# Norm turns, logits and router steps placed at other points of a fused attention and mixture kernel

### What is the reference?

```python
x = x + _L0_attn_ref(_layernorm(x), Wq, Wk, Wv)              # 16 heads of 8, one key and value head
x = x + _L0_ffn_ref(_layernorm(x), router_w, router_b, gate_w, up_w, down_w)
x = x + _L1_attn_ref(_layernorm(x), ...)                     # Taylor features, causal
x = x + _L1_ffn_ref(_layernorm(x), ...)

def _L0_ffn_ref(x, ...):                                     # 8 experts, top 2
    logits = einsum('bsd,ed->bse', x, router_w) + router_b
    probs = softmax(logits)
    top_p, top_i = top_k(probs, 2)
    top_p = top_p / sum(top_p)
    combine = einsum('bsk,bske->bse', top_p, one_hot(top_i))
    h = silu(x @ gate_w[e]) * (x @ up_w[e])
    return einsum('ebsd,bse->bsd', h @ down_w[e], combine)
```

### What does the change do?

In the first attention the two norm turns of the first half and its two groups of logits become ring tasks of units 11 to 14, read by VectorE; statistics, root and normalising go one unit earlier, the bias is added per group, and the counts go from unit 15 to key tile 5 of unit 14. In the mixture the first tile's turn stands ahead of the attention's last outputs, and the fourth norm turn, the second half's logits and router steps go between the first tiles. The second half's gates go from behind the mixture to pair 0 of the second attention.

```diff
--- before.py
+++ after.py
@@ -219,6 +219,7 @@
         self.rows, self.ahead_rows = sb("slot_rows", [P, SLOT_TILES]), sb("ahead_rows", [P, EXPERTS, EXPERTS])
         self.before, self.every = sb("before16", [P, P], BF16), sb("every16", [P, P], BF16)
         self.s_loaded = sem("s_router")
+        self.s_biased = sem("s_r_biased")
         self.s_rank, self.s_logit, self.s_shift, self.s_prob, self.s_route = (
             sem(f"s_r_{n}") for n in ("rank", "logit", "shift", "prob", "chain"))
         self.s_chosen, self.s_counts, self.s_spot, self.s_owner = (
@@ -288,15 +289,20 @@
         small["sel1"], small["sel2"] = self.sel[:, 0, s, :], self.sel[:, 1, s, :]
         return small, {n: t[:, s] for n, t in self.narrow.items()}, wide, per_tile
 
-    def vector_first(self, dve, part, bank):
+    def vector_bias(self, dve, part, c, bank):
+
+        first = TPC * (c - self.PARTS[part][0])
+        tiles = self.small["logit"][:, TPC * c:TPC * (c + 1), :]
+        dve.wait_ge(self.s_logit, c + 1)
+        dve.wait_ge(self.s_rank, 2 * EXPERTS + 3)
+        self.nc.vector.tensor_tensor(tiles, bank[:, EXPERTS * first:EXPERTS * (first + TPC)].rearrange("p (t e) -> p t e", t=TPC),
+                                     self.bias[:].unsqueeze(1).to_broadcast([P, TPC, EXPERTS]), ALU.add).then_inc(self.s_biased, 1)
+
+    def vector_first(self, dve, part):
 
         v = self.nc.vector
         small, narrow, wide, per_tile = self.views(part)
-        count = DISPATCH_TILES
-        dve.wait_ge(self.s_logit, self.PARTS[part][-1] + 1)
-        dve.wait_ge(self.s_rank, 2 * EXPERTS + 3)
-        self.chained(dve, v.tensor_tensor(small["logit"], bank[:, 0:count * EXPERTS].rearrange("p (t e) -> p t e", t=count),
-                                          per_tile(self.bias), ALU.add))
+        dve.wait_ge(self.s_biased, self.PARTS[part][-1] + 1)
         self.chained(dve, v.tensor_reduce(narrow["max"], small["logit"], axis=AX.X, op=ALU.max))
         self.chained(dve, v.tensor_tensor(small["mark"], small["logit"], wide("max"), ALU.is_equal))
         self.chained(dve, v.tensor_tensor(small["mark"], small["mark"], per_tile(self.rank), ALU.mult))
@@ -762,24 +768,29 @@
     EARLY = 8
     FIRST_HEADS = (0, 2, 1, 3)
     ITEM_HEADS = (2, 0, 3, 1)
-    NEXT_STATISTICS, NEXT_RSTD, NEXT_NORMALISE = {9: 0, 10: 1}, 11, {11: 0, 12: 1}
-    NEXT_TURN, NEXT_LOGITS, NEXT_COUNTS, NEXT_EXP = 4, {5: 0, 6: 1}, 0, 0
+    NEXT_STATISTICS, NEXT_RSTD, NEXT_NORMALISE = {8: 0, 9: 1}, 10, {10: 0, 11: 1}
+    NEXT_COUNTS, NEXT_EXP = 5, 0
     THIRD_RSTD, THIRD_TURN = 4, 7
     FIRST_LOAD = 2
     next_logits = pair_banks[1][:, 1, :]
     NORM_UNIT = {0: 2, 1: 3}
     MIDDLE = {0: ("query", 1), 1: ("turn", 2), 2: ("turn", 3), 3: ("query", 2), 4: ("key", 2), 5: ("key", 3),
-              6: ("value", 1), 7: ("query", 3)}
+              6: ("value", 1), 7: ("query", 3), 11: ("next_turn", 0), 12: ("next_turn", 1), 13: ("logits", 0), 14: ("logits", 1)}
+    LAST_TASK_AT = 1
     COPY_UNIT = {1: 1, 4: 2, 8: 3}
 
     TASK_AT, NEG_AT, OUTPUT_AFTER = 4, 6, 5
 
 
     score_banks = (banks[0], banks[1], banks[3])
+    def task_at(u):
+
+        return LAST_TASK_AT if u == UNITS - 2 else TASK_AT
+
     ring = []
     for u in range(UNITS):
         for kt in range(KT):
-            if kt == TASK_AT and u in MIDDLE:
+            if u in MIDDLE and kt == task_at(u):
                 ring.append(("task", u))
             if kt == NEG_AT and u + 1 < UNITS:
                 ring.append(("negated", u + 1))
@@ -897,6 +908,10 @@
                 pe.wait_ge(s_qcopy, n)
             elif name == "turn":
                 pe.wait_ge(norm.done, n + 1)
+            elif name == "next_turn":
+                pe.wait_ge(next_norm.done, n + 1)
+            elif name == "logits":
+                pe.wait_ge(router.s_biased, n + 1)
             elif name == "key":
                 pe.wait_ge(s_kcopy, n - 1)
             else:
@@ -910,6 +925,10 @@
                 project_q(n, bank)
             elif name == "turn":
                 norm.tensor(pe, n, [bank, bank])
+            elif name == "next_turn":
+                next_norm.tensor(pe, n, [bank, bank])
+            elif name == "logits":
+                router.tensor(pe, 0, n, bank)
             elif name == "key":
                 project_k(n, bank)
             else:
@@ -962,9 +981,8 @@
                 scores(u, kt, 1)
                 part_of_maximum(kt, 1)
                 part_of_values(kt, 0)
-                if u == UNITS - 2 and kt in NEXT_LOGITS:
-                    router.tensor(pe, 0, NEXT_LOGITS[kt], next_logits)
-                if last and kt == NEXT_COUNTS:
+                if u == UNITS - 2 and kt == NEXT_COUNTS:
+                    pe.wait_ge(s_red, turn_of_maximum(MAXES * UNITS - 1) + 1)
                     router.tensor_counts(pe, 0, next_logits)
                 scores(u, kt, 2)
                 part_of_maximum(kt, 2)
@@ -974,10 +992,6 @@
                 if 2 * kt + 1 == OUTPUT_AFTER and u:
                     outputs(u - 1)
 
-                if u == UNITS - 2 and kt == NEXT_TURN:
-                    pe.wait_ge(s_red, turn_of_maximum(MAXES * UNITS - 1) + 1)
-                    for c in range(2):
-                        next_norm.tensor(pe, c, norm_banks)
                 if last and kt == THIRD_TURN:
                     pe.wait_ge(s_red, turn_of_output(UNITS - 2) + 1)
                     next_norm.tensor(pe, 2, [pair_banks[0][:, 1, :], None])
@@ -1099,7 +1113,7 @@
         def unit(u):
             last = u == UNITS - 1
             for kt in range(KT):
-                if kt == TASK_AT and u in MIDDLE:
+                if u in MIDDLE and kt == task_at(u) and MIDDLE[u][0] not in ("next_turn", "logits"):
                     perform(u)
                 if kt == NEG_AT and not last:
                     negated(u + 1, ring_bank("negated", u + 1))
@@ -1211,6 +1225,12 @@
                     next_norm.statistics(dve, NEXT_STATISTICS[u])
                 if k == OUTPUT_AFTER and u:
                     divide(u - 1)
+                if u in MIDDLE and k == 2 * task_at(u) - 1:
+                    name, c = MIDDLE[u]
+                    if name == "next_turn":
+                        next_norm.vector_copy(dve, c, [ring_bank("task", u)] * 2)
+                    if name == "logits":
+                        router.vector_bias(dve, 0, c, ring_bank("task", u))
 
         for c in range(2):
             dve.wait_ge(s_x[c], 16)
@@ -1232,9 +1252,7 @@
             reduce(n)
         for u in range(UNITS - 1):
             step(u)
-        for c in range(2):
-            next_norm.vector_copy(dve, c, norm_banks)
-        router.vector_first(dve, 0, next_logits)
+        router.vector_first(dve, 0)
         router.vector_second(dve, 0)
         router.vector_shift(dve, 0)
         router.vector_starts(dve, 0, next_logits)
@@ -1442,7 +1460,7 @@
     COPY_AFTER = SLOT_TILES + 17
     OWNERS = 4
 
-    COUNTS, SPOTS, OWNED = 1, 1, 3
+    TURN3, LOGITS, FIRST, SECOND, COUNTS, STARTS, SPOTS, OWNED = 0, 1, 1, 2, 3, 3, 4, 6
 
     ADDS = {6: 0, 8: 1, 9: 2, 10: 3, 13: 4, 14: 5, 15: 6, 16: 7}
     STATISTICS, ROOTS, NORMALISE, TURN = {11: 0, 17: 1}, {12: 0, 18: 1}, {13: 0, 19: 1}, {14: 0, 20: 1}
@@ -1520,6 +1538,7 @@
                 pe.wait_ge(values.s_vcopy, n - 1)
             values.tensor(pe, n, VALUE_BANKS[n % 2])
 
+        turn(0)
         last_outputs(pe)
         pe.wait_ge(weights.s_loaded, 48 * EXPERTS)
         def load_owners(h, first):
@@ -1530,12 +1549,8 @@
                 skip_runtime_bounds_check_because="an owner counts the true ones of seven comparisons")
             return list(values_of)
 
-        router.tensor(pe, 1, 2, route_bank)
-        norm.tensor(pe, 3, spare_banks)
-        router.tensor(pe, 1, 3, route_bank)
         owners = load_owners(0, 0)
-        for n in range(2):
-            turn(n)
+        turn(1)
         for n in range(2 * S):
             h, s = divmod(n, S)
             if s % OWNERS == OWNERS - 2 and len(owners) < S * (h + 1):
@@ -1543,6 +1558,8 @@
             if n == S - 1:
                 owners += load_owners(1, 0)
             gate_up(n, owners[n])
+            if n == 0:
+                router.tensor(pe, 1, 2, route_bank)
             if n == COUNTS:
                 router.tensor_counts(pe, 1, route_bank)
             if n >= 2:
@@ -1551,6 +1568,10 @@
                 turn(n + 2)
             if n:
                 turn_hidden(n - 1)
+            if n == TURN3:
+                norm.tensor(pe, 3, spare_banks)
+            if n == LOGITS:
+                router.tensor(pe, 1, 3, route_bank)
             if h:
                 if s in TURN:
                     next_norm.tensor(pe, TURN[s], spare_banks)
@@ -1620,22 +1641,30 @@
             nc.vector.tensor_tensor(hidden[:, n % 2, :], silu[:, n % 2, :], gate_up_banks[n % 2][:, DFF0:2 * DFF0],
                                     ALU.mult).then_inc(s_prod, 1)
 
+        slot_copy(0)
         dve.wait_ge(s_results, UNITS)
```

(24 more changed lines are left out.)

### Where does the old version spend its time?

How to read it: one execution, slowest core, us unless ns; L and a number is a source line. 1 busy time by engine, 2 the same in 40 slices (tenths; PEclk the granted TensorE clock), 3 DMA queues, 4 the chain that set the end, 5 groups by cost and what they waited for, 6 DMA issues and landing times.

```text
span 855.7 us, 15757 instructions
## 1 busy us (share of the span) xinstructions
PE 801.1 (94%) x5578; PEld 312.4 (37%) x5578; DVE 660.2 (77%) x1099; ACT 590.0 (69%) x1073; POOL 297.8 (35%) x337
## 2 busy tenths in 40 slices
PE   5799999999999999979998789999999999999897
PEld 2112222232222222336665423233236422322496
DVE  5999999989999999535358597878784689778543
ACT  4059999989999999755665467767863586677522
POOL 2014123513000220655252674634542364336300
PEclk9569999999999999989999899999999999999999
DMA  2301313300224000023421475500310073000001
GB/s 62 43 1 27 57 39 63 58 2 6 34 50 163 30 2 2 11 84 86 127 79 47 102 106 68 74 0 22 93 36 1 6 97 47 1 1 2 0 2 49
DMA packets 44556, 38.13 MB, mean 45 GB/s; under 512 B 6208, under 2 KB 43008, under 8 KB 44416
## 3 DMA queue, kind: packets, MB, share of 16 engines
q1 hardware_dynamic: 41928, 32.47, 18.8%
q0 software_dynamic: 2048, 4.20, 1.9%
q10 hardware_dynamic: 504, 0.46, 0.4%
HBM read 14.50 MB, written 9.18 MB: 28 GB/s over the span
## 4 chain that ended last, share of the span: by engine, by line
PE 35%; DVE 12%; issue 4%; ACT 4%; POOL 1%; DMA 0%; ACTq 0%; DVEq 0%; POOLq 0%
PE bank L1811 11%; PE pair L1793 5%; PE bank L1832 3%; PE pair L1491 3%; DVE probs L1959 3%; ACT probs L1887 3%; PE bank L573 2%; PE pair L2075 2%; PE bank L1824 2%; DVE probs L1954 2%; PE bank L1507 2%; PE bank L2089 1%; DVE x L423 1%; PE bank L492 1%; DVE xn L107 1%
## 5 line engine op out<-in xcount | busy, mean ns | idle before, releaser
L1177 DVE TENSOR_REDUCE tops<-pair 128x1 f32<-128x1024 f32 x256 | 295.7, 1216 | 17.2 <-PE pair L856 14.3
L1072 ACT ACTIVATE probs<-bank 128x512 f32<-128x512 f32 x512 | 275.7, 595 | 33.8 <-PE bank L879 29.4
L1887 ACT ACTIVATE probs<-pair 128x1024 f32<-128x1024 f32 x192 | 152.1, 807 | 76.3 <-PE pair L1793 75.1
L888 PE MATMUL bank<-probs,v_op 128*32 128x256 f32 x2048 | 164.7, 394 | 5.1 <-ACT work L1085 5.1
L856 PE MATMUL pair<-k_op,first_arena 56*128 56x512 bf16 x480 | 149.5, 393 | 3.9 <-DVE tops L1177 2.3
L879 PE MATMUL bank<-first_arena,k_op 59*128 59x512 bf16 x480 | 148.0, 382 | 0.0
L1959 DVE TENSOR_SCALAR probs<-probs 128x1024 f32<-128x1024 f32 (+3 forms) x160 | 113.7, 719 | 24.6 <-ACT probs L1887 24.1
L1811 PE MATMUL bank<-probs,xnT 128*64 128x512 f32 (+3 forms) x512 | 118.5, 541 | 3.9 <-DVE probs L1959 3.7
L1954 DVE SCALAR_TENSOR_TENSOR probs<-probs,tri 128x256 f32<-128x256 f32 x128 | 74.4, 581 | 28.5 <-ACT probs L1887 27.2
L1723 POOL TENSOR_TENSOR square_sb<-work 128x512 f32<-128x512 f32 x32 | 37.2, 1163 | 128.7 <-ACT work L1896 128.6
L888 PEld LDWEIGHTS bank<-probs,v_op 128*32 128x32 f32 x2048 | 40.5, 108 | 110.2 <-ACT probs L1072 72.2
(11 more groups left out here) (220 smaller groups left out, 1024.8 us busy)
## 6 DMA issues: line engine op xcount, KB each, us to landing
second_arena<-parts SPq DMA_DIRECT2D x48, 128.0 KB, 4.3
first_arena<-parts SPq DMA_DIRECT2D x36, 96.0 KB, 3.2
first_arena<-parts SPq DMA_DIRECT2D x49, 64.0 KB
sorted_y<-work SPq DMA_DIRECT2D x46, 64.0 KB
first_arena<-parts SPq DMA_DIRECT2D x36, 32.0 KB, 2.0
first_arena<-early SPq DMA_DIRECT2D x12, 96.0 KB, 6.3
x<-x_in SPq DMA_DIRECT2D x4, 256.0 KB, 3.5
gate_up_sb<-gate_w SPq DMA_DIRECT2D x8, 128.0 KB, 4.2
```

What stands on the lines that cost most here:

```text
L888: mm = nc.tensor.matmul(banks[2][32 * h:32 * h + 32, cols], v_op[:, tile, :], probs[:, 2 * (kt % 2) + h // 2, h % 2, cols], start=(kt == 0 ...
L1072: nc.scalar.activation(probs[:, 2 * (kt % 2) + h // 2, h % 2, :], bank[:, :], ACT.Exp, scale=SCALE0 / COPIES0).then_inc(s_exp, 1)
L1177: nc.vector.tensor_reduce(tops[:, u, t, h:h + 1], pair_banks[turn % 2][:, :, :], axis=AX.XY, op=ALU.max).then_inc(s_red, 1)
L1887: nc.scalar.activation(probs[:, i % 4, :, q0:CH], pair_banks[i % 2][:, :, q0:CH], ACT.Square, bias=1.0, scale=0.25).then_inc(s_square, 1)
```

### How fast was the old version?

| what | before |
|---|---|
| median of three runs | 857.01 us |
| profiled execution, its own time / span | 858.24 us / 855.7 us |
| busy over the span: PE, DVE, ACT, POOL | 801.1, 660.2, 590.0, 297.8 us |
| 281 to 300 us (units of the first attention): PE, DVE, ACT busy | 18.65, 18.50, 18.10 of 19 us |
| 340 to 352 us (unit 14): PE, DVE, ACT busy | 12.00, 4.86, 8.60 of 12 us |
| 366 to 380 us: PE, DVE, ACT busy, granted clock | 10.65, 4.46, 9.41 of 14 us, 0.92 |
| 380 to 390 us (into the mixture): PE, DVE, ACT busy, granted clock | 8.19, 5.90, 1.61 of 10 us, 0.59 |
| 390 to 470 us (tile loop): PE, DVE, ACT busy, granted clock | 76.86, 45.50, 48.20 of 80 us, 1.00 |
| 470 to 488 us (into the second attention): PE, DVE busy | 13.47, 11.18 of 18 us |

### What did the forecast say?

The prediction took VectorE to set the first attention's pace up to the last head maximum, and TensorE to fill the loop turns. Its sum, 4 - 2 + 1.2 = 3.2 us faster (0.7 contained in the 4), gave 853.8 us, range 850.5 to 857.4.

### Did it help?

The edit cost 0.54% of the run time.

| what | before | after |
|---|---|---|
| median of four runs each | 856.87 us | 862.35 us |
| ratio, 95% interval | | 1.0054 (1.003 to 1.0077) |
| profiled execution, its own time / span | 858.24 / 855.7 us | 862.36 / 860.3 us |

The account below looks back on a forecast made before the run.

Parts of the forecast that it names:

- The rival path: Slow clock on first loop turns, outputs blocked longer for sorted tiles, tasks costing first attention 3 us: 859 us; slower had 0.13.
- The first turn now stands ahead of the last outputs, so TensorE holds them until then.: Before the mixture: last scatter ends near 374.9 us, first sorted tile lands near 378, TensorE holds the last outputs until then.
- The loop starts near 386 instead of 390: 4 us gained: Start of the mixture's tile loop: first Silu about 383.5 us instead of 387.00, loop near 386, 4 us gained.
- 2 us given back: First loop turns: second half's router work, 3.3 us on VectorE and 1.5 on TensorE, costs 2 us.
- about 0.7 us earlier: End of first attention: tasks cost about 2 us, units 14 and 15 return about 2.7, so 0.7 us earlier.
- half of it lost again: Gates moved from the gap after the mixture to pair 0: removes 2.6 us, half lost there, 1.2 in the sum.

### Why was the prediction wrong?

Forecast were 853.8 us, 3.2 us faster; the kernel became slower, 862.35 us against 856.87, a ratio of 1.0054. The rival path that was named at 859 us (slow clock on the first tiles, outputs blocked longer, tasks that cost the first attention 3 us) had two of its parts right, the clock and the outputs, and went further than its price.

**The main cause.** Two moves cost about the same, some 2 to 3 us each by the ratios, and both meet at the place where TensorE waits for the sorted rows before the first tile.

The first is the turn of the first sorted tile ahead of the attention's last outputs: TensorE stands 4.44 us at it and the outputs stand behind. Beside the change in the attention this move alone took the kernel from 857.72 to 861.17 us (ratios to the kernel before 1.0003 and 1.0031, with the router's steps ahead of the tiles in both). With the router's steps among the tiles it is 0.0022 and 0.0039 in the ratio.

The second is the second half's norm turn, logits and router steps in between the first tiles, a stretch in which TensorE runs at half clock behind that wait. Beside the change in the attention this move alone gave 861.35 us, against 857.72 without it (the two ran in different jobs; the ratios are 1.0037 and 1.0003, about 2.9 us); with the early turn in both kernels it is 861.17 and 862.68 us (1.0031 and 1.0059). Taken one by one, the two moves (0.0028 and 0.0034) and the gain from the gates (0.0005 to 0.0022) add up to a ratio of 1.0043 to 1.0060; measured is 1.0054. Each difference of two ratios is uncertain by about 0.003, so which of the two moves costs more is not settled.

That the clock is a reason for the second cost is shown by a kernel that kept the first turn behind the outputs and filled the wait with 12 spare matmuls. (The fifth product, VectorE's multiplication of the fifth tile's gate and up results, is the landmark from here on.) The granted clock stayed at 1.00, the first tile's two gate and up matmuls took 1.10 us instead of 1.95, and the fifth product came at 393.12 us, against 398.28 and 396.53 in two traces without the filling. The kernel took 855.69 us, where in the same job the one without the filling and with the gates behind the mixture took 861.35. Against 1.0003 with the router's steps ahead of the tiles, its ratio of 0.999 means that at full clock the router's placement, with the gates in pair 0, costs nothing that can be measured. What the filling alone would give with the steps ahead of the tiles was not run. The Trainium skill, "TensorE: Matmul & The Clock Gate", section on the HAM clock gate, names the same two levels, 1.2 and 2.4 GHz, and says that TensorE's own recent activity selects between them; the filled wait agrees.

In the kernel before TensorE is slow in the same place (0.50 from 378 to 388 us), with nearly the same work in it: the last norm turn (1.15 us), one group of logits (1.84 us) and two tiles' turns and gate and up matmuls. But there the norm turn and the logits stood in waits for VectorE, the other group of logits ran ahead of the slow stretch (0.96 us, at 376.50), and the third tile's gate and up matmuls came at full clock. In the changed kernel one group of logits and the norm turn lie at half clock between the tiles, and the other group behind them.

**"The first turn now stands ahead of the last outputs, so TensorE holds them until then."** The forecast had the first sorted tile near 378 us and took 4 us of gain from there on. TensorE could take it only at 380.58 after standing 4.44 us, with the last outputs, the last addition to x (+5.2 us) and the last norm behind it. The last scatter's issue ended 1.7 us later than forecast (376.57 instead of 374.9), since GpSimd's weight parts wait for the last maximum, which was 3.4 us later and not 2. And from there to the landing it took 3.87 us instead of the forecast's 3.1: the chain gives 2.23 us from the start of the last scatter to its landing and 2.52 for the first load, where the prediction took 2.11 us, the time in which the queue issued its four loads, as the landing. The Trainium skill, "DMA: Bandwidth & Descriptors", section on latency and other measured facts, puts the fixed cost of a DMA at about 2 us; the two transfers agree.

**"The loop starts near 386 instead of 390: 4 us gained", "2 us given back".** The first product did come 2.1 us earlier (386.52 against 388.65), but the fifth came 2.8 us later: 5 us given back within four tiles, where 2 were forecast. That is the term that was most mis-sized. The prediction compared VectorE's added time with the tile period of 390 to 470 us, which is one at full clock. At 0.50 the eight passes of a group of logits take 1.71 us instead of 0.95 and the gate and up pair 1.95 instead of 1.10. The slow clock was known (0.59 from 380 to 390 us) and stood in the rival path, but the term of 2 us has nothing for it.

**Left out: what the router's delay does to the second half's transfers.** The spots of the second half (the places of its rows in the sorted order) were known 4.5 us later relative to the tiles (first scatter 392.32 to 399.59 us, fifth product +2.8). The sync queue then waited 2.1 us for these scatters, with the stores of finished tiles behind the loads, and 1.2 us more were lost from the 22nd to the 24th product. All five kernels with the router among the tiles have this stop of 2.0 to 2.1 us; the three without it have none.

**The attention, "about 0.7 us earlier".** The tasks cost more than forecast: one and the same pair of ScalarE's exponentials in each unit stood 0.6 us later than before ahead of the first task (281.86 to 282.47 us) and 3.4 us later behind the last (339.84 to 343.19), a slip of 2.7 us, 1.6 of them with the two groups of logits, whose eight passes take TensorE 1.06 us each. The stalls of units 14 and 15 gave back 2.4 us. Net 0.3 us lost; alone the part measured no difference (857.72 us, ratio 1.0003). A further 0.6 us of the +0.9 at the attention's end was there before the first task and belongs to the execution: with the attention part alone, the same program up to there, that pair stood at 281.85.

**The gates, "half of it lost again".** This step held as far as the runs resolve it: the offset falls from 5.6 us at the mixture's end to 4.4 us in the second attention, against 1.2 to 1.3 us forecast. The two pairs of kernels that differ in the gates' place differ by 0.0005 and 0.0022 in their ratios. From the last product to the 13th mean square the three kernels with the gates in pair 0 took 138.3 to 139.9 us, the five with them behind the mixture, the kernel before among them, 140.2 to 141.0.

**The sum, as the traces have it:** +0.9 at the end of the attention, +1.9 more up to the fifth product, +0.3 to the 22nd, +1.2 at the stores, +1.3 at the end of the mixture, -1.2 in the second attention: +4.4 us, and the spans differ by 4.6.

**What stays open.** The +1.3 us at the end of the mixture go with a second fall of the clock (0.50 from 472 to 474 us). Three of the five kernels with the router among the tiles had it in their one trace, two did not, after idle times of TensorE that differ little: 1.79 us in the changed kernel, and 1.79 us too in the kernel before, which kept full clock. No run told whether the fall follows from the placement or from the execution. Open too is how far single traces speak for their kernel: with the router's steps among the tiles and the first turn and gates as before, twelve executions took 856.57 to 864.80 us, at mean granted clocks of 0.970 to 0.956. The intervals of the ratios (about 0.2% each way) don't allow a finer split of the costs.

### What carries over to other kernels?

Before work is moved from a serial stretch into a pipeline's first turns, look at the granted clock there, not in the steady stretch: a wait just ahead left TensorE at half speed for 10 us and more here, and then each moved matmul costs nearly twice (1.71 us instead of 0.95 for a group of logits) and stands in the path. On an engine or queue that takes its work in order, an instruction that waits for a transfer should not stand ahead of work that others wait for; here that cost twice, 3.45 us for the turn ahead of the outputs and 1.2 us for the loads ahead of the stores. When a landing is forecast, add the transfer of the producer and of the load, not the time in which the queue issued them. And when a kernel's executions spread by 8 us, look at the medians before a single trace is made to speak for it.

### What did the runs show of the hardware?

The length of the slow stretch at the start of the mixture varies between executions of nearly the same work: full clock was back from 390, 390, 394 and 395 us in the four kernels that have the router among the tiles and an unfilled wait, although TensorE resumed at 379.9 to 380.7 us in all. The Trainium skill, "TensorE: Matmul & The Clock Gate", section on the HAM clock gate, says that the moment of the change differs between runs of the same kernel; these traces agree, with some 5 us between the earliest and the latest. The fifth product follows it: 396.53 us where full clock was back from 390 and 398.28 where from 394, in two kernels that do the same up to there. Twelve matmuls that nobody needs, 2.75 us of work in a wait, kept the clock up; the fifth product then came at 393.12 us, 3.4 to 5.2 us before these two. Within one kernel the longer executions are those with the lower mean clock: with the router's steps among the tiles and all else of the mixture as before, 856.57 us went with 0.970 and 864.80 us with 0.956.
